# Score banks emptied in pairs, 16-bit levels transposed and applied values channel-major in the quantised attention stages

**Profiler page.** One profiled execution on the slowest core, in us unless ns is written; L12 is line 12 of the kernel. 1 busy time (PEld: TensorE's weight loads), 2 busy tenths in 40 slices (PEclk: granted clock), 3 DMA queues, 4 the chain that ended last, 5 costly groups with the idle time before them and its releaser, 6 DMA issues. The chain is left out here.

```text
span 1486.9 us, 37965 instructions
## 1 busy us (share of the span) xinstructions
PE 1412.6 (95%) x13248; PEld 1232.6 (83%) x13248; DVE 1160.2 (78%) x2158; ACT 851.8 (57%) x1673; POOL 972.4 (65%) x1000
## 2 busy tenths in 40 slices
PE   4999999999999987999999959999999999999985
PEld 3777777777777767999999958999999999999974
DVE  5899999999999966444444358989898989889873
ACT  3899999999999975444334333333444344343332
POOL 5888888888888873444444325666666666666653
PEclk9999999999999998999999979999999999999997
DMA  9100000000000000000000000000000000000000
GB/s 341 53 1 0 0 0 0 18 17 19 14 18 14 18 2 1 1 1 0 0 0 0 2 19 11 9 17 17 16 15 16 21 16 15 15 15 20 9 9 15
DMA packets 28734, 28.74 MB, mean 19 GB/s; under 512 B 6768, under 2 KB 27248, under 8 KB 28400
## 3 DMA queue, kind: packets, MB, share of 16 engines
q1 hardware_dynamic: 28656, 27.69, 5.9%
HBM read 23.49 MB, written 4.19 MB: 19 GB/s over the span
## 5 line engine op out<-in xcount | busy, mean ns | idle before, releaser
L348 POOL TENSOR_TENSOR att_y<-att_e,att_rows 128x1024 f32<-128x1024 f32 x128 | 242.8, 1897 | 13.8 <-DVE att_rows L264 7.1
L1264 ACT ACTIVATE rot_pT<-bank 128x512 f32<-128x512 f32 x128 | 76.5, 598 | 252.6 <-PE bank L1383 252.6
L337 POOL TENSOR_TENSOR att_half<-att_e 128x512 f32<-128x512 f32 x128 | 162.8, 1272 | 65.0 <-ACT att_e L463 64.8
L271 DVE TENSOR_REDUCE att_mx<-bank 128x4 f32<-128x512 f32 x256 | 173.5, 678 | 31.4 <-PE bank L575 30.2
L1195 POOL TENSOR_TENSOR rot_e<-rot_e,rot_rows 128x512 f32<-128x512 f32 x128 | 133.0, 1059 | 93.5 <-DVE rot_rows L1072 93.5
L281 DVE TENSOR_TENSOR att_e<-bank,att_mx 128x512 f32<-128x512 f32 x256 | 169.8, 684 | 2.3
L455 ACT ACTIVATE att_pT<-bank 128x512 uint8<-128x512 f32 x256 | 147.5, 610 | 38.9 <-PE bank L586 38.9
L586 PE MATMUL bank<-cst,att_y 128*128 128x128 f32 x1024 | 151.9, 282 | 2.4 <-POOL att_y L348 2.0
L100 PE MATMUL bank<-ff_h_high,ff_w_high 128*128 128x256 f32 x512 | 146.8, 287 | 6.3 <-DVE ff_h_low L747 6.3
L463 ACT ACTIVATE att_e<-att_e,att_sc 128x1024 f32<-128x1024 f32 x128 | 149.8, 1170 | 2.5 <-DVE att_e L281 2.5
L782 POOL TENSOR_TENSOR ff_g_low<-ff_gated,ff_g_high 128x256 fp32r<-128x256 f32 x128 | 93.4, 739 | 81.4 <-ACT ff_g_high L825 81.4
(11 more groups left out here) (151 smaller groups left out, 4424.9 us busy)
## 6 DMA issues: line engine op xcount, KB each, us to landing
att_cT<-in_ctxT SPq DMA_DIRECT2D x32, 128.0 KB, 2.0
rot_cT<-in_ctxT SPq DMA_DIRECT2D x32, 128.0 KB, 2.0
out<-rot_fin SPq DMA_DIRECT2D x32, 128.0 KB, 1.7
xs<-in_x SPq DMA_DIRECT2D x1, 3200.0 KB, 15.7
ff_w<-in_ff_w SPq DMA_DIRECT2D x1, 2048.0 KB, 11.7
ff_w<-in_ff_w SPq DMA_DIRECT2D x1, 1024.0 KB, 14.1
Wq<-in_Wq SPq DMA_DIRECT2D x1, 1024.0 KB, 15.5
Wk<-in_Wk SPq DMA_DIRECT2D x1, 1024.0 KB, 11.7
```

The source lines that it names most:

```text
L271: dve.tensor_reduce(mx[p][:, 4 * g:4 * g + 4], bank_s[g % 2][:, :].rearrange("q (h k) -> q h k", h=4), AX.X, ALU.max).then_inc(max_ready, 1)
L337: pool.tensor_tensor(half[:, hs, :], e[(r - 2) % 4][:, hs, 0:P // 2], e[(r - 2) % 4][:, hs, P // 2:P], ALU.add).then_inc(half_ready, 1)
L348: pool.tensor_tensor(y[p][:, hs, :], e[(r - 3) % 4][:, hs, :], rows[p][:, 2, hs, None].to_broadcast([P, 8, P]), ALU.mult).then_inc(y_ready, 1)
```

**Old kernel.**

| what | value |
|---|---|
| time, median of 3 runs (lowest to highest) | 1489.48 us (1487.96 to 1489.64) |
| the profiled execution: its own time, its span | 1488.73 us, 1486.9 us |
| VectorE, GpSimd, ScalarE busy in the whole span | 78%, 65%, 57% |
| TensorE matmuls, weight loads in the whole span | 95%, 83% |

**Task.**

```python
def _fq(x, delta, zp, n_bits):
    xi = _round_ste(x / delta) + zp
    xq = jnp.clip(xi, 0.0, 2.0 ** n_bits - 1.0)
    return (xq - zp) * delta

def _attn(x, ctx, wq, wk, wv, wo, bo, dq, dk, dv, dw):
    q = (x @ wq).reshape(b, n, H, DH).transpose(0, 2, 1, 3)
    k = (ctx @ wk).reshape(b, m, H, DH).transpose(0, 2, 1, 3)
    v = (ctx @ wv).reshape(b, m, H, DH).transpose(0, 2, 1, 3)
    sim = jnp.einsum('bhid,bhjd->bhij', _fq(q, dq, 128.0, 8), _fq(k, dk, 128.0, 8)) * SCALE
    attn = jax.nn.softmax(sim, axis=-1)
    out = jnp.einsum('bhij,bhjd->bhid', _fq(attn, dw, 0.0, 8), _fq(v, dv, 128.0, 8))
    out = out.transpose(0, 2, 1, 3).reshape(b, n, D)
    return out @ wo + bo

h1 = _ln(x, ln1_g, ln1_b)
x = _attn(h1, h1, a1_wq, ...) + x
h2 = _ln(x, ln2_g, ln2_b)
x = _attn(h2, context, a2_wq, ...) + x
```

**Patch.**

- Scores use four banks; one VectorE operation takes the maxima, or subtracts them, for two banks (8 heads, 1,024 elements per partition) where it took one bank (512). All eight score matmuls are issued in one go, over the four groups of 32 rows in turn.
- The normalised probabilities are written by GpSimd as 16-bit floats that are the level times 2^-24, are transposed as 16-bit floats, and ScalarE reads them from PSUM as 16-bit integers, 1,024 per operation in place of 512 32-bit floats. One bank holds them.
- The applied values come out with channels on the partitions: the values (32 columns, of which the other head's 16 are zero) are the stationary operand, the transposed probabilities move, and four groups of 32 output partitions are used in turn. The scaled output is then the transposed output; its transposes on TensorE and a ScalarE copy are gone.
- The floated copy of queries and values is two ScalarE operations.
- The normalisation and the last row operation take their factors as broadcast operands.
- The order of operations changes on VectorE, ScalarE and TensorE. Four more tiles are zeroed at the start and the identity is copied to 16 bits.

```diff
-        NV = 1
-        QV = dict(q=slice(0, D), v=slice(D, D + NV * D))
-        whole = [sb(f"whole{i}", [P, (1 + NV) * D], I8) for i in range(2)]
-        ints = [sb(f"ints{i}", [P, (1 + NV) * D], F16) for i in range(4)]
+        PAIR = 2 * DH
+        whole_q = [sb(f"whole_q{i}", [P, D], I8) for i in range(2)]
+        whole_v = [sb(f"whole_v{i}", [P, D], I8) for i in range(2)]
+        q16 = [sb(f"q16_{i}", [P, D], F16) for i in range(2)]
+        v16 = [sb(f"v16_{i}", [P, 2 * PAIR * (H // 2)], F16) for i in range(4)]
...
-        y = [sb(f"y{i}", [P, H, P]) for i in range(2)]
+        y = [sb(f"y{i}", [P, H, P], F16) for i in range(2)]
+        ident16 = sb("ident16", [P, P], F16)
...
-        o = [sb(f"o{i}", [P, D]) for i in range(2)]
...
-        bank_ln, bank_qk, bank_v, bank_o = sh.bank[0], sh.bank[1], sh.bank[2], sh.bank[7]
-        bank_s = [sh.bank[3], sh.bank[4]]
-        bank_t = [sh.bank[5], sh.bank[6]]
+        bank_ln, bank_qk, bank_vo = sh.bank[0], sh.bank[1], sh.bank[2]
+        bank_s = sh.bank[3:7]
+        pair_s = [sh.banks[:, (3 + 2 * n) * BANK:(5 + 2 * n) * BANK].rearrange("q (h k) -> q h k", k=P) for n in range(2)]
+        bank_t = sh.bank[7].bitcast(F16)
+        bank_level = sh.bank[7].bitcast(I16)
...
-                dve.tensor_scalar(sc[:, 5:6], sc[:, 5:6], 0.0, None, ALU.max).then_inc(steps_ready, 1)
+                dve.tensor_scalar(sc[:, 5:6], sc[:, 5:6], 0.0, LEVEL, ALU.max, ALU.mult).then_inc(steps_ready, 1)
...
+            for x in v16:
+                dve.memset(x[:, :], 0.0).then_inc(levels_set, 1)
             dve.memset(ones[:, :], 1.0).then_inc(levels_set, 1)
+            dve.tensor_copy(ident16[:, :], ident).then_inc(levels_set, 1)
...
-                        dve.tensor_scalar(xn[p][:, :], x_of(b, layer), mv[p][:, 0:1], rstd[p][:, 1:2],
-                                          ALU.subtract, ALU.mult).then_inc(xn_ready, 1)
+                        dve.scalar_tensor_tensor(xn[p][:, :], x_of(b, layer), mv[p][:, 0:1],
+                                                 rstd[p][:, 1:2].to_broadcast([P, D]),
+                                                 ALU.subtract, ALU.mult).then_inc(xn_ready, 1)
...
-                        dve.tensor_scalar(rows[p][:, 2, :], rows[p][:, 1, :], sc[:, 5:6], None,
+                        dve.tensor_tensor(rows[p][:, 2, :], rows[p][:, 1, :], sc[:, 5:6].to_broadcast([P, H]),
                                           ALU.mult).then_inc(row_ready, 1)
...
-                def row_max(g):
+                def row_max(n):
                     b, p = t - 1, (r - 1) % 2
...
+                        dve.wait_ge(scores_done, b + 1)
+                        dve.tensor_reduce(mx[p][:, 8 * n:8 * n + 8], pair_s[n], AX.X, ALU.max).then_inc(max_ready, 1)
+
+                def subtract(n):
                     b, p = t - 1, (r - 1) % 2
                     if live(b, N):
...
+                        dve.wait_ge(max_ready, 2 * b + n + 1)
+                        if n == 0:
                             wait_from(dve, y_ready, 2 * (b - 3))
-                        dve.tensor_tensor(e[(r - 1) % 4][:, 4 * g:4 * g + 4, :],
-                                          bank_s[g % 2][:, :].rearrange("q (h k) -> q h k", h=4),
-                                          mx[p][:, 4 * g:4 * g + 4, None].to_broadcast([P, 4, P]),
+                        dve.tensor_tensor(e[(r - 1) % 4][:, 8 * n:8 * n + 8, :], pair_s[n],
+                                          mx[p][:, 8 * n:8 * n + 8, None].to_broadcast([P, 8, P]),
                                           ALU.subtract).then_inc(sub_ready, 1)
...
                 statistics()
                 row_max(0)
+                row_max(1)
                 normalised()
-                row_max(1)
+                denominators(0)
+                denominators(1)
+                denominators(2)
                 subtract(0)
                 subtract(1)
-                denominators(0)
-                row_max(2)
-                denominators(1)
-                denominators(2)
-                subtract(2)
-                row_max(3)
-                subtract(3)
...
+                def queries():
+                    b, p = t, r % 2
+                    if live(b, N):
+                        act.wait_ge(q_whole, b + 1)
+                        wait_from(act, scores_done, b - 1)
+                        act.activation(q16[p][:, :], whole_q[p][:, :], ACT.Copy).then_inc(q_ready, 1)
...
-                        act.wait_ge(q_whole, b + 1)
-                        act.wait_ge(v_whole, NV * (b + 1))
+                        act.wait_ge(v_whole, b + 1)
                         wait_from(act, av_done, b - 3)
-                        act.activation(ints[r % 4][:, :], whole[r % 2][:, :], ACT.Copy).then_inc(ints_ready, 1)
+                        act.activation(v16[r % 4][:, :].rearrange("k (n c d) -> k n c d", c=4, d=DH)[:, :, ::3, :],
+                                       whole_v[r % 2][:, :].rearrange("k (n c d) -> k n c d", c=2, d=DH),
+                                       ACT.Copy).then_inc(v_ready, 1)
 
                 def scaled_output():
 
                     b, p = t - 4, r % 2
                     if live(b, N):
                         act.wait_ge(av_done, b + 1)
-                        wait_from(act, oT_done, b - 1)
-                        act.activation(o[p][:, :], bank_o[:, 0:D], ACT.Copy, scale=scs[layer_of(r, -4)][:, 4:5]).then_inc(o_ready, 1)
-
-
-                def levels(g):
...
+                        act.wait_ge(yT_done, 2 * b + n + 1)
+                        if n == 0:
                             wait_from(act, av_done, b - 1)
-                        act.activation(level[p][:, g * BANK:(g + 1) * BANK, 0], bank_t[g % 2][:, :],
+                        act.activation(level[p][:, n * 8 * P:(n + 1) * 8 * P, 0], bank_level,
                                        ACT.Copy).then_inc(pT_ready, 1)
...
-                def turned_output():
-
-                    b, p = t - 4, r % 2
-                    if live(b, N):
-                        act.wait_ge(oT_done, b + 1)
-                        wait_from(act, proj_done, b - 1)
-                        act.activation(oT[p][:, :, :].rearrange("c k t -> c (k t)"), bank_o[:, D:2 * D],
-                                       ACT.Copy).then_inc(oT_ready, 1)
...
+                whole_values()
+                whole_queries()
                 levels(0)
-                whole_q()
                 scaled_output()
                 turned_norm()
+                queries()
+                key_bytes()
+                exponentials(0)
+                exponentials(1)
                 levels(1)
-                turned_output()
-                whole_v()
-                key_bytes()
-                floated_ints()
-                exponentials(0)
-                levels(2)
-                levels(3)
-                exponentials(1)
+                values()
...
+                    wait_from(pe, oT_ready, upto(b - 4, N))
                     for k in range(KD):
-                        mm = pe.matmul(bank_v[:, 0:D], kv[:, k, :], wv[:, k, :], start=(k == 0), stop=(k == KD - 1))
+                        mm = pe.matmul(bank_vo[:, 0:D], kv[:, k, :], wv[:, k, :], start=(k == 0), stop=(k == KD - 1))
                     mm.then_inc(v_done, 1)
...
-                    pe.wait_ge(pT_ready, 4 * b + 4)
-                    pe.wait_ge(ints_ready, b + 1)
+                    pe.wait_ge(pT_ready, 2 * b + 2)
+                    pe.wait_ge(v_ready, b + 1)
+                    pe.wait_ge(v_whole, upto(b + 5, N))
                     wait_from(pe, oT_ready, b)
-                    v = ints[r % 4][:, QV["v"]]
-                    for s in range(H):
-                        h = s % 4 // 2 * 8 + s // 4 * 2 + s % 2
-                        mm = pe.matmul(bank_o[:, h * DH:(h + 1) * DH], pT[p][:, s, :], v[:, h * DH:(h + 1) * DH],
-                                       start=True, stop=True)
+                    v = v16[r % 4]
+                    for m in range(KD):
+                        for c in range(2):
+                            for g in range(4):
+                                n = (2 * (4 * m + g) + c) * PAIR
+                                mm = pe.matmul(bank_vo[32 * g:32 * g + 32, D + m * P:D + (m + 1) * P],
+                                               v[:, n:n + PAIR], pT[p][:, 4 * g + 2 * m + c, :],
+                                               start=(c == 0), stop=(c == 1))
                     mm.then_inc(av_done, 1)
 
-
-                def scores(g):
+                def scores():
                     b, p = t - 1, (r - 1) % 2
                     if live(b, N):
-                        if g == 0:
-                            pe.wait_ge(ints_ready, b + 1)
-                            pe.wait_ge(k_bytes, 2 * b + 2)
-                        wait_from(pe, sub_ready, 4 * b + g - 1)
-                        q = slice(32 * g, 32 * g + 32)
```

(137 more changed lines are left out.)

**Predicted.** VectorE's in-order step was taken to bound the quantised stages: 8.18 us falls to 7.5, plus 0.2 for coupling, 7.7; 0.5 less over 64 steps saves 31 us, less about 1 for zeroing: 1458 us, range 1438 to 1486.

**Effect.** The edit cost 4.3% of the run time.

| | before | after |
|---|---|---|
| time, median | 1488.72 us (1487.66 to 1489.64, 4 runs) | 1553.14 us (1550.51 to 1554.99, 4 runs) |
| the profiled execution's span | 1486.9 us | 1550.8 us |
| quantised stages, 59 steps from the fifth BATCH_NORM_STATS2 to the last | 483.1 us, 8.19 a step | 540.5 us, 9.16 a step |
| from the last of these statistics to the end | 974.2 us | 982.1 us |

The kernel became slower: ratio 1.0432, 95% interval 1.0414 to 1.045. Of the 64 us between the spans, 57 arise in the quantised stages, 8 behind them, and the start is 1.5 us shorter.

The account below looks back on a forecast made before the run.

Parts of the forecast that it names:

- The step that failed: Quantised stages: VectorE's in-order step, 8.18 us, was to fall to 7.5 us before the allowance for coupling.
- The terms for VectorE's wide operations: VectorE's step, quantised stages: four wide operations in place of eight save about 0.08 us each, 0.3 in all.
- the vanished pause for scores: VectorE's step: its 0.41 us pause for a score matmul goes, since all scores are issued before the maxima.
- 0.2 us for closer coupling: Quantised step: 0.2 us added because scores wait for the last subtraction, all four banks being one buffer.
- The added zeroing: Start of the kernel: zeroing more tiles was to cost about 1 us.
- The named way to the other side: Quantised step: chain through all engines, 8.4 us, about 1503 us, if score and value matmuls don't overlap; slower: chance 0.12.
- the prediction's term for the later stages: Behind the quantised stages: the later stages were to stay as they were, no change in time.

**Why the prediction was wrong.**

- **The step that failed.** The prediction summed VectorE's step as the operations of the kernel before at their old durations, less what wide operations save, and got 7.5 us. Without naming it, that sum carried the normalisation of x at its old length, 0.40 to 0.44 us, wherever it stood in the step. The change puts it behind two back-to-back maxima, where GpSimd is in a 1.90 us multiplication reading SBUF, and it waits for that to end: mean 1.44 us between 100 and 500 us, and up to 1.99 in the whole run. This is the main cause of the loss. With only its second operand read from PSUM instead of SBUF (scores in place of the factor, so that the division by the standard deviation is left out) the operation took 0.47 us and the kernel 1480.2 us instead of 1553.1; with only its place moved to the head of VectorE's step it took 0.47 us and the kernel 1460.7 us.
- **It was the place, not the form.** The old one-tensor form at the new place waited too, and the kernel took 1546.7 us; the new form at the old place cost nothing (1487.4 us against 1488.9). The page "SBUF — State Buffer" of the Trainium skill, section "Who interferes with whom", says that VectorE and GpSimd share a pair of SBUF ports as an exclusive lock held for a whole instruction, and that a VectorE instruction contends for it when it has two SBUF inputs (against a GpSimd instruction that reads SBUF) or runs in a two-port mode, which tensor_scalar can enter. The traces agree for both forms: the new one ends 0.28 us and the old one 0.15 us after the GpSimd operation, and the new form with its second input in PSUM doesn't wait.
- **The old profile held the warning.** In the kernel before, the normalisation ended 0.15 us after a GpSimd operation in most steps; the schedule let that operation end 0.25 us after it began, so there was next to nothing to wait for (0.44 us instead of the 0.40 of the steps without such a neighbour). The two times it came early, it lasted 0.68 and 0.96 us.
- **One wait became three.** A step of the kernel after is 9.16 us on average. Of that about 7.39 us are VectorE's own work (a step of 8.84 us in its trace without a wait for the projection, less the 1.84 us from the start of its normalisation to the next operation, plus the 0.39 us that this takes without a wait). The normalisation's wait adds 0.96 us (1.435 less 0.475), and 0.75 us are VectorE waiting at the residual addition for TensorE's output projection. TensorE, in order, waited 1.7 us a step for the normalised input, and its granted clock fell from 1.00 to a mean of 0.88. In steps at the lower level (0.50 at 301 us) four products with the value weights took 2.02 us, and VectorE waited 0.85 us for the output projection; in one at 1.00 they took 1.10 us and VectorE didn't wait. The page "TensorE: Matmul & The Clock Gate" of the Trainium skill, section "What's actually happening", has it that activity lifts TensorE's clock to its higher level. The trace agrees in so far as the clock read 0.51 and 0.50 from 317 us on, right behind a wait of 2.03 us for the normalised input, and with the normalisation moved to the head of the step it stayed at 1.00 from 100 to 500 us. TensorE's waiting time as such doesn't tell the two apart: between 300 and 400 us it was about 21 us in both.
- **How it divides.** With the wait for GpSimd alone removed, by the operand in PSUM, the step fell by 1.25 us (9.16 to 7.91), and moving the operation early as well as out of GpSimd's way gave 0.31 more (7.60). The second part is the late place: with the operand in PSUM, TensorE still waited for its input, and in the first layer, at a clock of 0.93 between 100 and 200 us, steps took 8.23 us instead of 7.63.
- **What was right.** The terms for VectorE's wide operations, the vanished pause for scores, and 0.2 us for closer coupling made 7.7 us a step and 1458 us. With the normalisation moved to the head of VectorE's step the change gave 7.60 us and 1460.7 us. That the totals lie so close is in part luck: in that kernel's trace the steps were 0.1 us shorter than forecast, 6 us in all, and what lies behind the quantised stages, which the prediction left unchanged, took 11.7 us more than before, of which 9.6 are the pauses named below. The added zeroing, put at 1 us, didn't show: the quantised stages' fifth step began 1.5 us earlier in both kernels. ScalarE and GpSimd weren't the limit in the kernel after (80% and 79% busy between 300 and 400 us).
- **The named way to the other side** was a chain through all engines, at 1503 us, if the score and value matmuls didn't overlap. They did: eight score matmuls took 0.40 us, sixteen value matmuls 0.41 us at a granted clock of 1.00 (0.62 at 0.51). The chain did hold VectorE for 0.75 us a step, but because its link through the normalised input was late.
- **Still open.** The 8 us of the 64 that lie behind the quantised stages are four pauses of TensorE, 2.05 to 2.43 us each and 8.6 together, one per round of the rotary stage's loop, whose code the change doesn't touch. All four profiled kernels built on the changed program have them (8.6 to 9.8 us in all), the two built on the old one don't. So the prediction's term for the later stages, no change, was wrong too. The changed program moved 1.39 MB in 85 packets on the first instruction queue, the old one 0.82 MB in 50, which points to the loading of code; that was not tested.

**What to carry to other kernels.**

An operation of VectorE that reads two SBUF tensors, or is a tensor_scalar from SBUF to SBUF (both measured here in 32-bit floats, against GpSimd operations that read SBUF), belongs where GpSimd idles or has little left to run; one with two tensors can instead get one of them from PSUM. When operations are moved, compare each one's end with the end of the GpSimd operation that it overlaps: a constant distance (here 0.15 or 0.28 us) means that its end is set by that operation, and that its length will grow if it is moved to where more of that operation is left. A small operation that feeds TensorE belongs early in an in-order step, since its delay can be paid again in TensorE's waits and clock: without any wait for GpSimd the early place was still worth 0.31 us a step here.

**What the runs showed of the hardware that was not expected.**

- A 256-element scalar_tensor_tensor with both tensors in SBUF took 0.47 us undisturbed and up to 1.99 us behind a GpSimd operation; with one tensor in PSUM it took 0.47 us inside one.
- It delays GpSimd in turn: GpSimd's one-element addition right behind took 0.37 us on average; with the PSUM operand at the same place it took 0.19.
- TensorE kept a granted clock of 1.00 at 78% busy (normalisation first), and fell to 0.88 at 79% (kernel after): the busy share of a long stretch didn't tell which, nor did the waits of its matmuls, about 21 us in all in both between 300 and 400 us. The longest single wait differed, 1.1 us against 2.4, but it is no sure sign either: with the PSUM operand the clock was 0.93 between 100 and 200 us with no wait over 0.9 us, and 1.00 between 300 and 400 us with waits up to 1.2.
- Score matmuls on different groups of 32 rows, and value matmuls on different groups of 32 columns, overlap: eight of the first took 0.40 us, where two on one group had taken 0.39, and sixteen of the second took 0.41 us at a granted clock of 1.00, where eight 16-bit transposes with as many columns each, on the whole array, took 0.62.
